# Where the gated activations of an expert layer are transposed: TensorE, or VectorE and ScalarE together

### What is the reference?

```python
xt = x.reshape(b * s, d)                                  # 4096 rows of 512
scores = jax.nn.sigmoid(xt @ gate_w.T)
top_scores, top_idx = jax.lax.top_k(scores, 2)
...
h = jnp.einsum('td,edh->eth', xt, w1)
u = jnp.einsum('td,edh->eth', xt, w3)
y = jnp.einsum('eth,ehd->etd', jax.nn.silu(h) * u, w2)
routed = jnp.einsum('etd,te->td', y, combine)
shared = jax.nn.silu(xt @ sw1) * (xt @ sw3) @ sw2
return (routed + shared).reshape(b, s, d)
```

### What does the change do?

The transpose of the product leaves TensorE. After the product VectorE transposes `act_sb` in blocks of 32x32 into a new tile `act_q`, one instruction over 128x384 (`quarter_turn`). Each block is then turned in itself but lies in the wrong quarter of the partitions, so ScalarE copies them to their places in `act_t`: for each of the four source quarters g and four target quarters q one copy of 32 partitions, with three blocks of 32 columns in it (two where the hidden width ends), sixteen copies in all (`move`). TensorE's `at` is gone from the step and from the end of both stages. `act_sb` has one buffer instead of two; the product waits for the block transpose of the tile before, the block transpose for the product and for the moves of the tile before, and the last of the sixteen copies releases `down`. On ScalarE the moves now stand before `to_copy`. The semaphores keep their names: `a` product, `at` block transpose, `ate` moves.

```diff
-        act_sb = sb("act_sb", [P, 2, HP])
+        act_sb = sb("act_sb", [P, HP])
         act_t = sb("act_t", [P, 2, HC, P])
+        act_q = sb("act_q", [P, HP])
...
+        def quarter_blocks(k):
+            for g in range(QP):
+                for q in range(QP):
+                    m = HC if (HC - 1) * P + q * QW < H else HC - 1
+                    yield (act_t[q * QW:(q + 1) * QW, k % 2, 0:m, g * QW:(g + 1) * QW],
+                           act_q[g * QW:(g + 1) * QW, :].rearrange("p (c q j) -> p c q j", c=HC, q=QP)[:, 0:m, q, :])
...
-                def at_copy(n, k):
+                def move(n, k):
                     act.wait_ge(ss["at"], n + 1)
                     if k >= 2:
                         act.wait_ge(ss["dn"], n - 1)
-                    nc.scalar.copy(act_t[:, k % 2], psum[:, 5, 0:HP].rearrange("p (c n) -> p c n", c=HC)).then_inc(ss["ate"], 1)
+                    for dst, src in quarter_blocks(k):
+                        i = nc.scalar.copy(dst, src)
+                    i.then_inc(ss["ate"], 1)
...
                 def step(n, k):
+                    if k >= 1:
+                        move(n - 1, k - 1)
                     if ss is sh and k < count - 3:
                         to_copy(n + 3, k + 3)
-                    if k >= 1:
-                        at_copy(n - 1, k - 1)
...
-                def at(n, k):
-                    pe.wait_ge(ss["a"], n + 1)
-                    if k >= 1:
-                        pe.wait_ge(ss["ate"], n)
-                    for c in range(HC):
-                        i = nc.tensor.transpose(psum[:, 5, c * P:(c + 1) * P], act_sb[:, k % 2, c * P:(c + 1) * P], ident)
-                    i.then_inc(ss["at"], 1)
...
-                    if k >= 1:
-                        at(n - 1, k - 1)
                     up(n, k, expert(n))
...
-                    if k >= 2:
-                        dve.wait_ge(ss["at"], n - 1)
-                    nc.vector.tensor_tensor(act_sb[:, k % 2, 0:H], psum[:, 3 + k % 2, 0:H], silu[:, :], ALU.mult).then_inc(ss["a"], 1)
+                    if k >= 1:
+                        dve.wait_ge(ss["at"], n)
+                    nc.vector.tensor_tensor(act_sb[:, 0:H], psum[:, 3 + k % 2, 0:H], silu[:, :], ALU.mult).then_inc(ss["a"], 1)
...
+                def quarter_turn(n, k):
+                    dve.wait_ge(ss["a"], n + 1)
+                    if k >= 1:
+                        dve.wait_ge(ss["ate"], n)
+                    nc.vector.transpose(act_q[:, :], act_sb[:, :]).then_inc(ss["at"], 1)
...
                     gated(n, k)
+                    quarter_turn(n, k)
```

More of the change, by code:

```diff
@@ L625, in _ @@
         def _(pool):
-            nc.gpsimd.memset(act_sb[:, :, H:], 0.0).then_inc(s_zero, 1)
+            nc.gpsimd.memset(act_sb[:, H:], 0.0).then_inc(s_zero, 1)
             for i in range(2):
@@ L843, in experts @@
                     run_steps(act, count, step, u)
-                at_copy(count - 1, count - 1)
+                move(count - 1, count - 1)
             def scores_of(t0, m):
@@ L1086, in experts @@
                     run_steps(pe, count, step, u)
-                at(count - 1, count - 1)
                 if shared:
```

### Where does the old version spend its time?

One profiled execution on the slowest core, in us unless ns is written; L12 is line 12 of the kernel. 1 busy time (PEld: TensorE's weight loads), 2 busy tenths in 40 slices (PEclk: granted clock), 3 DMA queues, 4 the chain that ended last, 5 costly groups with the idle time before them and its releaser, 6 DMA issues.

```text
span 1524.5 us, 21932 instructions
## 1 busy us (share of the span) xinstructions
PE 1408.5 (92%) x6059; PEld 702.8 (46%) x6060; DVE 894.5 (59%) x2655; ACT 508.0 (33%) x1042; POOL 451.3 (30%) x431
## 2 busy tenths in 40 slices
PE   6997899999999999899899983799999999999996
PEld 3552223333433333455455542455555555555553
DVE  4898998888788764678687754233333333333331
ACT  4662466666676777112021121011111111111110
POOL 0000000000000000000222242677777777777771
PEclk9997999999999999999999996899999999999998
DMA  7685310310320000566677661244444444444442
GB/s 223 218 240 158 76 39 4 83 38 5 71 55 5 5 5 24 156 185 183 155 177 187 169 98 47 46 70 69 70 69 69 70 69 69 69 70 69 69 69 35
DMA packets 124855, 136.81 MB, mean 90 GB/s; under 512 B 37047, under 2 KB 86591, under 8 KB 124775
## 3 DMA queue, kind: packets, MB, share of 16 engines
q1 hardware_dynamic: 101350, 96.56, 24.5%
q0 software_dynamic: 21520, 37.84, 14.3%
q10 hardware_dynamic: 1904, 1.46, 0.3%
HBM read 87.03 MB, written 48.83 MB: 89 GB/s over the span
## 4 chain that ended last, share of the span: by engine, by line
PE 72%; DVE 13%; DMA 6%; issue 5%; ACT 2%; POOL 1%; SPq 1%; ACTq 0%; DVEq 0%; POOLq 0%
PE psum L1051 27%; PE psum L1062 14%; PE psum L964 9%; PE psum L946 7%; PE psum L928 6%; PE psum L878 3%; DVE arena L1244 3%; DVE psum L1242 2%; PE psum L1034 2%; DMA xq<-xn_rows 2%; DMA xn_rows<-xg 2%; PE psum L949 1%; DVE stats L1125 1%; PE psum L1025 1%; DMA attn_cur<-attn_rows 1%
## 5 line engine op out<-in xcount | busy, mean ns | idle before, releaser
L1051 PE MATMUL psum<-arena,xg_t 128*128 (+2 forms) x1648 | 519.3, 469 | 20.2 <-DVE xg_t L1214 19.9
L1051 PEld LDWEIGHTS psum<-arena,xg_t 128*128 128x128 f32 x1648 | 312.2, 195 | 182.1 <-issue 31.9
L786 ACT ACTIVATE arena<-psum 128x512 f32<-128x512 f32 (+3 forms) x640 | 303.1, 536 | 170.7 <-PE psum L946 84.6
L648 POOL DMA_INDIRECT table<-const,slot_i x64 | 62.3, 973 | 856.4 <-DVE slot_i L1429 750.2
L664 POOL DMA_INDIRECT xq<-xn_rows,quad_rows x284 | 271.4, 956 | 97.1 <-issue 86.5
L1062 PE MATMUL psum<-arena,act_t 128*128 (+3 forms) x618 | 282.5, 593 | 1.2 <-ACT act_t L814 0.7
L1244 DVE TENSOR_REDUCE arena<-psum 128x1 f32<-128x512 f32 x384 | 251.3, 684 | 40.2 <-PE psum L928 39.6
L928 PE MATMUL psum<-arena 96*128 96x512 bf16 (+3 forms) x640 | 217.9, 359 | 18.3 <-DVE arena L1242 9.9
L1325 DVE TENSOR_TENSOR act_sb<-psum,silu 128x352 f32<-128x352 f32 x103 | 54.0, 524 | 279.4 <-ACT silu L836 195.0
L946 PE MATMUL psum<-arena 99*128 99x512 bf16 (+3 forms) x640 | 214.3, 352 | 1.5 <-ACT arena L786 0.4
L836 ACT ACTIVATE silu<-psum 128x352 f32<-128x352 f32 x103 | 47.7, 463 | 462.8 <-PE psum L1051 419.0
(11 more groups left out here) (138 smaller groups left out, 891.7 us busy)
## 6 DMA issues: line engine op xcount, KB each, us to landing
arena<-qk_parts SPq DMA_DIRECT2D x48, 256.0 KB, 6.0
arena<-in_w SPq DMA_DIRECT2D x16, 704.0 KB
arena<-in_x SPq DMA_DIRECT2D x32, 256.0 KB, 4.3
x<-in_x SPq DMA_DIRECT2D x32, 256.0 KB
xn_rows<-xg SPq DMA_DIRECT2D x32, 256.0 KB
xq<-xn_rows SPq DMA_DIRECT2D x128, 64.0 KB
out_rows<-y_sb SPq DMA_DIRECT2D x32, 256.0 KB
qk_parts<-arena SPq DMA_DIRECT2D x16, 384.0 KB, 3.2
```

The lines of the kernel that those rows point to most:

```text
L786: nc.scalar.activation(probs[:, at_b % PS, d * P:], psum[:, NA + at_b % NBK, 0:CH - d * P], ACT.Exp, scale=float(HD) ** -0.5).then_inc(s_e, 1)
L1051: i = nc.tensor.matmul(psum[:, bank + k % 2, 0:w], xg_t[:, k % 2, c, :], rhs, start=c == 0, stop=c == DC - 1)
```

### What were the times without the change?

| | |
|---|---|
| median of 3 runs | 1513.74 us |
| span of the profiled execution | 1524.5 us |
| TensorE busy | 1408.5 us (92%) |
| VectorE busy | 894.5 us (59%) |
| ScalarE busy | 508.0 us (33%) |
| GpSimd busy | 451.3 us (30%) |
| L1051 (`up`), 1648 records | 519.3 us |
| L1062 (`down`), 618 records | 282.5 us |
| L814 (`at_copy`), 103 | 49.3 us |
| L1034 weight loads (`at`), 309 | 40.2 us |

### What happened to the run time?

Run time went down by 1.5%.

The changed kernel takes 1491.9 us (median of 4, 1488.4 to 1493.8) against 1515.7 for the kernel before on the same chip: a ratio of 0.985, with a 95% interval of 0.9825 to 0.9874, so 23 us less (19 to 27). The forecast was 28.4 less. By the medians alone it is 23.8 us. The profiled execution after has a span of 1486.5 us, 38 under the one of before.

What follows compares the result with a forecast made beforehand. TensorE, busy 92% of the span, was taken as the bound, fully in the routed stage, partly in the shared. Routed -22.8, shared -4.3, start -3, end +1.7 sum to -28.4: 1485 us from 1513.7, range 1477 to 1508.

Steps and rivals of the forecast that it cites:

- The price of the transposes: TensorE, routed stage: three transposes removed save 0.33 us per block, 22.8 us over about 69 blocks.
- The moves: ScalarE: sixteen copies per tile take 4.5 us without overlap, 2.7 with it, and fit under TensorE in the routed stage.
- The edge of the window: Routed stage: moves have a window of 5.1 us, 0.32 each, before they delay TensorE's next `down`.
- rival (a): Routed stage: moves over 0.373 us each let ScalarE set the step, slower than before; 1560 us at 0.41; chance 13%.
- Block transpose, VectorE and GpSimd in the routed stage: Routed stage: VectorE's block transpose takes 0.56 us at no cost; GpSimd keeps 0.35 us of cover.
- Rival (b): Routed gain partly eaten by GpSimd's cycle or dearer moves, or VectorE's shared-stage debt dearer; 1500 us; chance 14%.
- The routed start: First routed blocks: `up(1)` follows `up(0)` at once and `down(0)` starts earlier; -3 us (-1 to -4).
- The end: Last tile: `down` starts later, behind block transpose and moves, perhaps at the lower clock; +1.7 us (0.8 to 4).
- The shared stage: Shared tiles, net: plain steps -5.6, groups +0.7, +0.3 and +0.6, last four steps -0.3; sum -4.3 us.
- Plain steps: Shared stage, steps without expert choice: 8.66 us becomes 8.33, 0.33 gained in each of about 17, 5.6 us.
- the debt of VectorE at the choosing steps: Shared stage: VectorE's added work makes the product late, `up` waits 0.9 us; group 0 +0.7, group 1 +0.3 us.
- The hole of the earlier trace rows: TensorE idle 6.8 us at 747 until a transfer of `attn_cur` lands; said it may belong to that execution alone.

Runs made afterwards that it cites:

- e7: Changed kernel with all sixteen copies kept in their own quarter, all of 96 columns, so the result is wrong; 1492.9 us in one run.
- e10: Changed kernel with the sixteen copies reordered, target quarter in the outer loop and source quarter in the inner; 1499.0 us, ratio 0.9856 to the kernel before.
- e12: Changed kernel with TensorE's transposes in shared tiles 9-12, 17-20, 25-31 and the last routed block; 1491.6 us against 1519.0 before, ratio 0.981.
- e3: Changed kernel with the block transpose and moves in the shared stage only, TensorE's transposes kept in the routed stage; 1519.6 us against 1521.9 before, ratio 0.9974.
- e5: Kernel before, with only one expert's weights loaded and used by every routed block, so outputs differ; 1509.1 us against 1517.6, ratio 0.9944.
- e2: Changed kernel with the block transpose and moves in the routed stage only, TensorE's transposes kept in the shared stage; 1500.0 us against 1521.9 before, ratio 0.9852.
- e4: Changed kernel with VectorE transposing the next tile's gathered rows ahead of the block transpose in the shared stage; 1498.3 us, ratio 0.9854 to the kernel before.
- e6: Changed kernel with only one expert's weights loaded and used by every routed block, so outputs differ; 1487.3 us against 1517.6 before, ratio 0.9804.
- e11: Changed kernel with the shared block transpose cut to 32 of 384 columns from the second tile on, so the result differs; 1493.2 us, ratio 0.979 to before.
- e1: The changed kernel measured again, unaltered; 1501.1 us against 1521.9 for the kernel before, ratio 0.9862.
- e8: Changed kernel with four of each routed block's sixteen copies split into three, 24 in all; 1499.7 us, ratio 0.9884 to the kernel before.
- e9: Changed kernel with 24 routed copies, the split pieces of two moves alternating so each changes quarter; 1531.8 us against 1521.8 before, ratio 1.0072.
- the light pair: The kernel before and the changed kernel, each with only one expert's weights loaded (e5 and e6); 1509.1 and 1487.3 us.

### Why was the prediction right, and which terms were off?

**The price of the transposes, 0.33 us per routed block: right.** 65 steps went from 7.643 to 7.313. I read it from starts, not from the record of 0.49 us; 0.49 per tile would have made 34 us.

**The moves, 4.5 us and free: right, for the reason given.** They took 4.37, without overlap. That starts must stay in their quarter for an overlap was carried over from the Trainium skill's page "VectorE: DVE Perf Modes", section "Two Vector instructions with no wait between them", which speaks of VectorE alone; e7 and e10 show that ScalarE does likewise, 3.17 us against 4.37 and 4.36. The sum did not need it, as said: the step is 7.31 at 3.17, 4.37 and 5.10 us. The edge of the window was right too (5.1 and no loss in the steady step), and so was rival (a)'s point from which it decides: I put it at moves of 5.97 us, and at 5.98 the step was 7.75, 0.1 above the old one, since product, block transpose and gaps came to 1.77 and not 1.67. The same page's "Rules for kernel authors" sends a 128x128 transpose to TensorE. Where TensorE is the bound and the others idle, the trace speaks against it: 0.33 us gained per block. At the choosing steps and at the end it speaks for it: where e12 follows it, the wait for `rank` is 0.49 us instead of 2.8 and the last stretch 19.5 instead of 21.6.

**Block transpose, VectorE and GpSimd in the routed stage: right.** 0.58 us (0.56 predicted), no effect on the gathers (956 ns, the same as before), the scatter still waits for `y`. Rival (b)'s contention did not come.

**The routed start, -3: mis-sized, since it rested on an idle of one profile.** From silu 0 to 5 it went from 39.0 to 35.7, but e3 and e5, with the old routed stage, took 37.5 and 37.3. The difference is 1.7, just five steps of 0.33. From silu 0 to 70 it is 23.2 us (e3 to after), and the 69 blocks had already 22.8 of it: of the -3 there is -0.4 left. The long wait before `at(0)` that I priced from the earlier trace rows is in neither of the other two profiles with the old routed stage. TensorE at `at(0)` in the profile of before, then in e3:

```profile
970.33 0.90 PE L1034 MATMUL psum<-const,act_sb 128*128 128x128 f32 x3 [7.10 <-DVE act_sb L1325]
```

```profile
965.15 0.55 PE L1050 MATMUL psum<-const,act_sb 128*128 128x128 f32 x3 [1.11 <-DVE act_sb L1342]
```

It is 1.11 us in e5 too. Behind it the `up` of before took 6.2 us at a granted clock of 0.79, that of e3 5.0 at 1.00. TensorE and ScalarE after:

```profile
945.99 12.57 PE L1052 MATMUL psum<-arena,xg_t 128*128 x32 [17.42 <-DVE xg_t L1212]
960.05 2.84 PE L1063 MATMUL psum<-arena,act_t 128*128 x6 [1.49 <-ACT act_t L824]
```

```profile
953.86 0.47 ACT L847 ACTIVATE silu<-psum 128x352 f32<-128x352 f32 x1 [28.59 <-issue]
955.53 4.36 ACT L824 COPY act_t<-act_q 32x96 f32<-32x96 f32 x16 [1.20 <-DVE act_q L1333]
959.92 0.46 ACT L847 ACTIVATE silu<-psum 128x352 f32<-128x352 f32 x1
```

`up(1)` does follow `up(0)` at once, as said; `down(0)` starts 6.2 us after silu(0), where it was 7.9. But that front was only moved: silu(1) stands behind the moves.

**The end, +1.7: right.** It was +2.1, with `down` at the lower clock, as I had allowed for. In e2 and e10, behind the same wait, it ran at the full one (2.84 us), and the rest was 20.2 us, +0.7; in e4, e6 and e11 it was 22.6 to 22.8. The row of after:

```profile
1471.15 4.23 PE L1063 MATMUL psum<-arena,act_t 128*128 x6 [3.65 <-ACT act_t L824]
```

**The shared stage, -4.3: mis-sized too.** Plain steps were right, 8.66 to 8.33. The step of the working that failed is the debt of VectorE at the choosing steps: I put group 0 at +0.7 us and group 1 at +0.3. From silu to silu group 0 (steps 9 to 12) went from 35.8 to 36.9 where the clock held and 39.8 in e1, where it did not: +1.0 to +4.0. Group 1 (17 to 20) went from 36.4 to 36.6 and 38.3: +0.2 to +1.9. The other profiles bear it out. In group 0 those with TensorE's transposes there have 35.7 to 35.8 us (e2, e5, e12), and e3, e7, e8, e9 and e10 36.9, e6 38.2, e4 39.8. In group 1 it is 35.7 to 37.2 for the former and 37.3 to 38.5 for the latter. I had the mechanism and put the wait at the wrong place: I expected `up` to wait 0.9 us for the transposed x; in fact TensorE waited 2.8 for `rank`, which stands on VectorE behind both transposes, and I had priced nothing of what the low clock costs behind it, up to 2.9 us in one `up`. The sigmoid steps were as said: silu late by 0.88 us, and caught up in the next step (9.21, then 7.46). A part of what is gained also ends at the hole. From silu 0 to silu 9 the block transpose saves exactly 2.1 us (76.16 to 74.06 in every profile that has it there but e4, 73.6). But the hole ends when `attn_cur` lands, and can take it back. Up to silu 14 it is 129.8 us before and 130.2 in e2. With the block transpose it is 128.9 to 129.6 in e3, e7, e8, e9 and e10, so that nearly nothing is left there, but 127.2 in e11, 126.2 and 126.0 in after and e1, and 123.6 in e4; in the light pair it went from 128.0 to 123.2. Likewise what group 0 loses: where it took 39.8, step 13 took 12.2 (e1) and 10.2 (e4), where it took 36.9, 15.3 to 18.6. Groups 2 and later can't be priced from these profiles: group 2 took 28.7 to 34.5 us with TensorE's transposes and 30.7 to 33.8 with the block transpose. With e2 the same as e1, and e3 worth 4 us, the whole stage comes to between 0 and -4 instead of -4.3.

So the sum would be some -21 for the routed stage from its first silu to the end of the span (553.7 us in e3 and 553.2 in e5 to 532.7 in after; predicted -24.1; against the profile of before, with its slow start, -22.6), and 0 to -4 for the shared one: -21 to -25, of which 23, 21, and 21 to 22 us were measured in the three comparisons. Start, end and shared stage were all forecast too favourably, so the forecast of 28.4 did not come near by errors that cancelled; it was 5 us too high, mostly in the start and the shared stage.

**The hole of the earlier trace rows was no accident.** I wrote that it may belong to that execution alone; it is in every profile, with 1.6 to 8.0 us. The one that did belong to it was the wait of 7.10 us at the routed start, which I had taken for the rule. Taking differences off the median was right all the same, as two spans of the changed kernel differ by 13 us.

### What carries over to other kernels?

Work that the bounding engine is spared counts by the distance of the starts in its full queue, not by the instruction's record, and whatever replaces it on idle engines is free in the steady step up to a window that can be worked out from the trace of before; beyond it the ring of the new engine sets the step, and the gain had turned round between 5.1 and 6.0 us of moves. Decide such a change stage by stage, and step by step: where the receiving engine feeds the bound one, as at the choosing steps and at the very end, the old way had the shorter waits (e12). A wait of some 2 us on TensorE is to be priced with the slower matmuls that may follow it. And before an idle stretch of one profile is priced as a gain, look whether a second profile with the same code there has it: here 7.1 us in one were 1.1 in two others.

### What did the runs show of the hardware?

- ScalarE copies of 32 partitions overlap only while their quarter stays: at 96 columns the starts are 0.17 to 0.18 us apart while the quarter stays (e7) and 0.28 at a change, by 269 ns of one copy; at 32 columns 0.12 (e8, three in 0.46 us) and 0.23 (e9). A change of the source's quarter alone is enough (e10, 4.36 us for sixteen).
- A copy of 32 partitions costs what rows of 128 partitions gave (272 and 246 ns worked out for 96 and 64 columns): 269, 241 and 213 ns at 96, 64 and 32 columns (after, e8), so a fixed part of some 185 by an estimate from the three.
- After a wait of 2.8 to 3.1 us for `rank` in group 0 TensorE went on at 2.4 GHz in some profiles (`up` 5.0 us in after, e3, e7, e8, e9 and e10) and fell to 1.2 GHz in others (6.2 to 7.9 in e1, e4 and e6). After 2.7 us in group 1 it fell in all six that have such a wait (6.6 to 6.7 in e1 and e6 to e10). After 1.9 to 2.0 us e11 shows one of each (6.7 and 5.0), after 2.3 us e3 the full clock (5.0), and after 0.5 to 1.2 us it was the full one in groups 0 and 1 of every profile (4.95 to 5.0). What decides between them was not tried.
